# A sandwich of eight sublayers on one core: another order in the ternary MLP, and in the state-space sublayer whole PSUM banks per level, a written-out loop, and no filler products

## The chip, the cores and the metric

The program runs on one core of a Trainium2 chip. The metric is the device time in microseconds (us) of one execution. Below, TensorE is PE, its weight loads PEld, VectorE DVE, ScalarE ACT, GpSimd POOL and SyncE SP, as in the profile.

## The reference

Four layers, each of two sublayers, are applied to x of shape (8, 512, 256). Every sublayer is wrapped in two layer norms: `x = x + norm(sublayer(norm(x)))`. The change touches the second and the third of the eight. The second is an MLP with ternary weights:

```python
h = gelu(einsum('bsd,fd->bsf', x, ternary(W1)) + b1)   # 256 -> 1024
out = einsum('bsf,df->bsd', h, ternary(W2)) + b2        # 1024 -> 256
```

The third is a state-space scan with 8 heads, 64 states and 64 values per head, over 512 steps:

```python
dt = softplus(dt_proj + dt_bias)
dA = exp(A * dt);  dB = B_proj * dt
h_t = dA_t * h_{t-1} + dB_t (outer) x_t      # x_t: silu of a causal convolution
y_t = C_t . h_t
out = ((y + D * x_heads) * silu(z)) @ W_out.T
```

## The kernel before, in words

Sublayers follow one another, and in each a loop runs over the 8 batch rows ("batches" below). Every engine has its own instruction stream in a fixed order, and semaphores tie the streams together. x stays in SBUF. Next weights are loaded by SP one sublayer ahead.

**MLP (`gelu_mlp`).** A batch is cut into 8 blocks f of 128 hidden rows. Call F_f the first product of block f (L929: 4 matmuls of 512 columns into bank `psH[f % 4]`), S_f the second product (L938: 8 matmuls of 256 columns, accumulated over f in the two banks `psO`), and T the 8 transposes of the next batch's normalised x (L132). Between F_f and S_f stand, for each f: the Gelu on ACT (L912), its rounded copy `h_hi` on ACT (L915), and the remainder `h_lo` on DVE (L827), here lo_f. S_f waits for lo_f. PE's order before is F0 F1 F2, then F_f S_(f-3) in turn, with T ahead of S3, and S5 S6 S7 at the end with nothing between them. Before the next batch's F0, ACT rounds the turned x (L904) and DVE forms its remainder (`rest_of_x`, L822). DVE also takes the finished product out of `psO` (`take_output`, L834), computes statistics of the next input (L107) and of the last output (L180), and normalises both (L120, L191). Each normalisation waits for an inverse square root on POOL (L125, L200).

**State space (`state_space`).** A chunk is 64 steps. Within a chunk the decays are built up over six levels L of a binary tree. At level L, PE (`level`, L1605, halves k = 0 and 1 of 64 records each in the trace) forms small products into four banks `psL`, of which half of the columns are used. DVE multiplies C (`update`, L1291) and POOL multiplies B (`update`, L1415) by decay totals for the next level, and DVE copies the new products under a mask into `SD` (`place`, L1302: 2 copies of 256 columns per half, so 4 per level). Level L of PE waits for both updates and for the placing of level L-1 of the same half.

After the levels, B is turned back (`turn_inputs`, L1614), the chunk states are formed (`states`, L1627 on PE, L1312 to L1319 on DVE), products within chunks (`intra`, L1642) and between chunks (`inter`, L1658) go into the banks Y, and DVE adds them to the skip term (`add_skip`, L1325). Around these stand the projections of the next batch (`rows`, L1544: the parts B, X, C) and its step sizes: dt is computed on DVE, turned on PE (L1573), rounded on ACT, and spread over partitions by four products with a one-hot matrix (`spread_steps`, L1588). ACT copies each spread (L1495, `dtb`) and takes the exponential (L1496, `dA`). From the four `dA` DVE forms the totals (L1265) and then convolves the new x (L1272, L1276). The spreads and rows alternate between two banks, and a spread waits until ACT has emptied the bank two uses before.

`keep_busy` (L1579) are products into `psY` that nothing reads: 3 ahead of the spreads and 2 ahead of the third and of the fourth.

PE's loop over batches is a hardware loop of 7 passes and one written-out last batch.

## Time and profile before

| | us |
|---|---|
| median of 3 runs | 2406.39 (2405.6 to 2409.78) |
| the profiled execution | 2415.68 |
| its span, first to last instruction | 2414.0 |
| PE busy (share of the span) | 2175.8 (90%) |
| DVE busy | 1712.4 (71%) |
| ACT busy | 1057.8 (44%) |
| POOL busy | 963.8 (40%) |
| mean granted TensorE clock | 0.954 |

Times in the trace count from the span's start. The MLP runs from about 231 to 410 us, the state-space sublayer from about 411 to 1080 us. An engine that is busy 90% of the span is not the limit in every stretch: what counts in a stretch is the wait that ends last there. The clock column is 1.00 at 2.4 GHz and 0.50 at 1.2 GHz.

### The profile page before, as it was taken

What the parts mean: (1) busy time and instruction counts of PE and PEld (TensorE: products, weight loads), DVE (VectorE), ACT (ScalarE), POOL (GpSimd) and SP (SyncE); (2) the same over time, 40 slices, a digit from 0 to 9 for tenths busy, and PEclk for the clock granted to TensorE, in tenths of its full rate; (3) what the DMA queues carried; (4) which work ended last, traced back from release to release, by engine and by line L of the source; (5) the groups of instructions that cost most, each with busy time, mean ns of one, the idle gap of its engine ahead of it and who ended that gap; (6) DMA issues with size and microseconds to landing.
All of it is one profiled execution on the core that took longest, in us unless ns stands there. A gap on an engine that the chain in (4) does not pass through costs nothing. (4 is left out here: it accounts for less than half of the span.)

```text
span 2414.0 us, 55160 instructions
## 1 busy us (share of the span) xinstructions
PE 2175.8 (90%) x20916; PEld 1487.9 (62%) x20916; DVE 1712.4 (71%) x3765; ACT 1057.8 (44%) x1655; POOL 963.8 (40%) x849
## 2 busy tenths in 40 slices
PE   7998888899999999988889999979899999989995
PEld 5776777466656665666544544547566666666663
DVE  4666777667887788768868878779655555546887
ACT  3444554444333433325356666655233333333331
POOL 0211223545654564553412223234566555550111
PEclk9998898999999999989989999989999999999998
DMA  4001000000000000000000000010100000000000
GB/s 133 1 0 52 1 0 14 2 2 3 3 2 2 2 2 2 2 3 22 13 1 1 0 0 0 1 40 1 35 1 0 0 0 0 0 1 9 17 17 26
DMA packets 21603, 24.88 MB, mean 10 GB/s; under 512 B 3649, under 2 KB 20033, under 8 KB 21185
## 3 DMA queue, kind: packets, MB, share of 16 engines
q1 hardware_dynamic: 21440, 22.50, 2.9%
q8 instruction: 129, 2.11, 0.4%
q14 instruction: 34, 0.27, 0.0%
HBM read 18.30 MB, written 4.19 MB: 9 GB/s over the span
## 5 line engine op out<-in xcount | busy, mean ns | idle before, releaser
L2038 DVE TENSOR_SCALAR l_wts<-l_psS,l_k_norm 128x384 f32<-128x384 f32 (+3 forms) x512 | 242.9, 544 | 73.9 <-PE l_psS L2308 73.5
L200 POOL TENSOR_TENSOR out_rs<-out_ve,minus_half 128x4 f32<-128x4 f32 x64 | 70.7, 1104 | 476.8 <-DVE out_ve L185 476.7
L1544 PE MATMUL l_psT<-l_xnT,arena 128*128 128x512 f32 x512 | 233.7, 604 | 0.0
L2573 POOL TENSOR_TENSOR l_kv_lo<-l_kv,l_kv_hi 128x1024 fp32r<-128x1024 f32 x64 | 152.1, 2381 | 121.3 <-ACT l_kv_hi L2623 121.3
L125 POOL TENSOR_TENSOR in_rs<-in_ve,minus_half 128x4 f32<-128x4 f32 x64 | 73.6, 1150 | 263.9 <-DVE in_ve L112 263.8
L2197 ACT ACTIVATE l_wts<-l_wts,l_decay 128x1280 f32<-128x1280 f32 x128 | 166.3, 1360 | 6.8 <-DVE l_wts L2038 6.8
L1544 PEld LDWEIGHTS l_psT<-l_xnT,arena 128*128 128x128 f32 x512 | 95.1, 192 | 106.9 <-issue 93.6
L2104 POOL TENSOR_SCALAR_AFFINE_SELECT l_wts<-l_wts 128x512 f32<-128x512 f32 (+1 forms) x93 | 70.6, 789 | 186.7 <-ACT l_wts L2197 186.7
L207 POOL TENSOR_TENSOR x<-x,l_out_y 128x256 f32 (+1 forms) x172 | 129.3, 781 | 29.5 <-DVE l_out_y L191 29.5
L1605 PEld LDWEIGHTS l_psL<-l_Ct,l_Bt 64*64 64x64 f32 x6144 | 102.0, 136 | 55.6 <-issue 51.8
L2623 ACT CAST l_kv_hi<-l_kv 128x1024 fp32r<-128x1024 f32 x64 | 67.0, 1046 | 150.6 <-DVE l_kv L2496 149.9
L1605 PE MATMUL l_psL<-l_Ct,l_Bt 64*64 64x32 f32 x6144 | 109.4, 222 | 23.8 <-issue 10.0
L120 DVE TENSOR_SCALAR xn<-x,in_mv,in_rs 128x256 f32 (+1 forms) x224 | 100.3, 511 | 36.7 <-POOL in_rs L125 36.2
L1415 POOL TENSOR_TENSOR l_Bt<-l_Bt,l_tot 128x512 f32<-128x512 f32 x80 | 115.8, 1466 | 19.4 <-PE l_psL L1605 18.5
L2305 PE MATMUL l_psS<-l_q,l_kz 32*128 32x512 f32 (+3 forms) x1024 | 99.0, 478 | 22.7 <-DVE l_wts L2038 22.7
L1083 PE MATMUL l_psH<-l_xnT,arena 128*128 128x512 f32 x256 | 117.9, 592 | 1.2 <-ACT l_xnT L139 1.2
L1091 PE MATMUL l_psO<-arena,l_h 128*128 128x256 f32 x512 | 118.3, 379 | 0.0
L2719 PE MATMUL l_psC<-arena,l_headsT 128*128 128x256 f32 x512 | 116.2, 380 | 0.0
L1091 PEld LDWEIGHTS l_psO<-arena,l_h 128*128 128x128 f32 x512 | 96.5, 190 | 30.6 <-issue 19.8
L191 DVE TENSOR_SCALAR l_out_y<-o,out_mv,out_rs 128x256 f32<-128x256 f32 x172 | 88.9, 579 | 31.1 <-POOL out_rs L200 31.1
L2719 PEld LDWEIGHTS l_psC<-arena,l_headsT 128*128 128x128 f32 x512 | 94.9, 190 | 11.6
L180 DVE BATCH_NORM_STATS2 out_st<-o 128x6 f32<-128x256 f32 x256 | 89.5, 413 | 16.0 <-PEq L2429 13.0
(316 smaller groups left out, 5380.0 us busy)
## 6 DMA issues: line engine op xcount, KB each, us to landing
x<-x_dram SPq DMA_DIRECT2D x8, 512.0 KB, 7.2
arena<-l_W_dram SPq DMA_DIRECT2D x4, 1024.0 KB, 9.3
out_dram<-x SPq DMA_DIRECT2D x8, 512.0 KB, 2.9
arena<-l_W_in_dram SPq DMA_DIRECT2D x1, 2056.0 KB, 8.3
arena<-l_W_V_dram SPq DMA_DIRECT2D x1, 1024.0 KB, 5.8
arena<-l_W_O_dram SPq DMA_DIRECT2D x1, 1024.0 KB, 7.7
arena<-l_Wq_dram SPq DMA_DIRECT2D x2, 256.0 KB, 3.5
arena<-l_Wk_dram SPq DMA_DIRECT2D x2, 256.0 KB, 4.0
```

What stands on the lines that cost most here:

```text
L120: ve.tensor_scalar(self.xn[:, t:t + 1, :], self.x_tile(n, t), self.mv[:, t, 0:1], self.rs[:, t:t + 1], ALU.subtract, ALU.mult).then_inc(se ...
L207: self.nc.gpsimd.tensor_tensor(xt, xt, self.y[:, t:t + 1, :], ALU.add).then_inc(self.added, 1)
L1083: mm = nc.tensor.matmul(psH[f % HB][:, :], W1[:, c, f * P:(f + 1) * P], xnT[:, c, 1:T + 1], start=c == 0, stop=c == EC - 1)
L1091: mm = nc.tensor.matmul(half_bank(t), h[:, f, t * P:(t + 1) * P], W2[:, f, :], start=f == 0 and t % 2 == 0, stop=f == FT - 1, skip_group_c ...
L1415: gp.tensor_tensor(b, b, t[:, :, :, 1:2].to_broadcast([P, 2, T // (2 * m), m]), ALU.mult).then_inc(b_ready, 1)
L1544: mm = te.matmul(ps[:, :], w["W_in"][:, c, cols:cols + P], xnT[:, c, 1:T + 1], start=c == 0, stop=c == EC - 1)
L1605: mm = te.matmul(psL[2 * k + b][hf * DS:(hf + 1) * DS, at:at + 32], Bt[r, p, t:t + DS], late, start=True, stop=True, skip_group_check=True)
L2038: ins = ve.tensor_scalar(wts[:, f, 4 * par + k, cols(t)], psS[n % RING][:, T_COL[t][0] - first:T_COL[t][0] - first + T_COL[t][1]], k_norm[ ...
L2197: sc.activation(v, v, ACT.Exp, scale=decay[:, h:h + 1]).then_inc(exp_ready, 1)
L2305: mm = te.matmul(ps, lhs[slot, f, t * P:(t + 1) * P], q[slot, f, 0:n], start=t == REGIONS[j][0], stop=False, skip_group_check=True)
L2573: nc.gpsimd.tensor_tensor(kv_lo[t % 3][:, half, :, :], kv[n % 2][:, :, :], kv_hi[t % 3][:, half, :, :].bitcast(F32), ALU.subtract).then_in ...
L2719: mm = nc.tensor.matmul(psC[t][:, 0:E], headsT[:, t % 2, k, :], W_O[:, k, :], start=k == 0, stop=k == 7)
```

## The change

In the MLP, PE's order becomes, per batch i: F0, S6 of batch i-1, F1, S7 of i-1, F2, F3, S0, F4, S1, F5, T, S2, F6, F7, S3, S4, S5. The last two second products of a batch thus stand among the first products of the next. DVE computes the next input's statistics first in a batch, takes the output after lo_1, and forms the next remainder of x ahead of lo_7. In the state-space sublayer, a level writes whole banks, three pairs of banks take turns by level, and `place` copies once per level and bank, 512 columns each, after both updates. `keep_busy` is gone. The spreads stand behind `intra(i, 0)` and `intra(i, 1)`, two each, and all X rows behind them. PE's loop is written out 8 times.

```diff
@@ gelu_mlp, DVE
             def body(i, before, more):
-                if before:
-                    take_output(i - 1)
+                if more:
+                    a.statistics(eng, i + 1)
                 rest_of_h(i, 0)
                 rest_of_h(i, 1)
-                if more:
-                    a.statistics(eng, i + 1)
+                if before:
+                    take_output(i - 1)
                 rest_of_h(i, 2)
...
-                for f in range(5, FT):
+                for f in range(5, FT - 1):
                     rest_of_h(i, f)
                 if more:
                     rest_of_x(i + 1)
+                rest_of_h(i, FT - 1)
@@ gelu_mlp, PE
-            def body(i, more):
+            def body(i, before, more):
                 eng.wait_ge(x_ready, i * EC + EC)
-                for f in range(FT + AHEAD):
...
+                first_product(i, 0)
+                if before:
+                    second_product(i - 1, FT - 2)
+                first_product(i, 1)
+                if before:
+                    second_product(i - 1, FT - 1).then_inc(o_psum, 1)
+                first_product(i, 2)
+                first_product(i, 3)
+                eng.wait_ge(o_taken, i * 2 + 2)
+                eng.wait_ge(w_ready, 3)
+                second_product(i, 0)
+                eng.wait_ge(w_ready, 2)
+                first_product(i, 4)
+                second_product(i, 1)
+                first_product(i, 5)
+                if more:
+                    a.tensor(eng, i + 1)
+                second_product(i, 2)
+                first_product(i, 6)
+                eng.wait_ge(act_ready, i * FT + FT - HB)
+                first_product(i, 7)
+                eng.wait_ge(w_ready, 4)
+                for f in range(3, FT - 2):
+                    second_product(i, f)
@@ state_space, DVE
-            def place(i, L, k):
+            def place(i, L):
...
+                if L:
+                    wait_apart(g, eng, placed, i * 12 + 2 * L)
                 for b in range(2):
-                    data = psL[2 * k + b][:, 0:256].rearrange("p (a j m) -> p a j m", a=8, m=m)
+                    data = level_banks[L % 3][b][:, :].rearrange("p (a j m) -> p a j m", a=16, m=m)
...
                     for k in range(2):
                         update(i, L, k)
-                        place(i, L - 1, k)
+                    place(i, L - 1)
@@ state_space, PE
-            def keep_busy(count):
-                for _ in range(count):
-                    te.matmul(psY[0][:, :], w["W_in"][:, 0, 0:P], w["W_in"][:, 0, 0:512], start=True, stop=True)
...
-                    eng.wait_ge(placed, i * 24 + 4 * (L - 1) + 2 * k + 2)
+                if L >= 3:
+                    eng.wait_ge(placed, i * 12 + 2 * (L - 3) + 2)
...
                 states(i)
-                if more:
-                    spread_steps(i + 1)
-                    for j in range(2):
-                        rows(front(i + 1, X + j), X + j, j * P)
                 intra(i, 0)
+                if more:
+                    spread_steps(i + 1, 0, 2)
                 intra(i, 1)
                 if more:
-                    for j in range(2, NPAIR):
+                    spread_steps(i + 1, 2, NPAIR)
+                    for j in range(NPAIR):
                         rows(front(i + 1, X + j), X + j, j * P)
...
-            each_batch(eng, body)
+            for i in range(NB):
+                body(i, i < NB - 1)
```

How the rows move, at three places. First, DVE in the loop body of the MLP; before, from its head (`l_h_lo` rows are lo_f, `o<-l_psO` is the taken output):

```order
L834 TENSOR_TENSOR o<-l_psO,arena 128x512 x2
L827 TENSOR_TENSOR l_h_lo<-l_h_act,l_h_hi 128x512
...
L107 BN_STATS in_st<-x 128x6
...
L120 TENSOR_SCALAR xn<-x,in_mv,in_rs 128x256 x4
...
L827 TENSOR_TENSOR l_h_lo<-l_h_act,l_h_hi 128x512
L821 ISA
L822 TENSOR_TENSOR l_x_lo<-l_psT,l_x_hi 128x512
L821 REGISTER_ALU
L822 TENSOR_TENSOR l_x_lo<-l_psT,l_x_hi 128x512
L876 REGISTER_ALU
L876 COMPARE_AND_BRANCH
```

The same loop body now:

```order
L107 ISA
L107 BN_STATS in_st<-x 128x6
...
L826 TENSOR_TENSOR l_h_lo<-l_h_act,l_h_hi 128x512
L211 ISA
L833 TENSOR_TENSOR o<-l_psO,arena 128x512 x2
...
L821 TENSOR_TENSOR l_x_lo<-l_psT,l_x_hi 128x512
L825 REGISTER_ALU
L826 TENSOR_TENSOR l_h_lo<-l_h_act,l_h_hi 128x512
L875 REGISTER_ALU
L875 COMPARE_AND_BRANCH
```

The taking of the output moved from the head to behind two remainders, the statistics moved to the head, and one remainder moved behind that of x.

Second, PE in the state-space loop between the chunk states and the rows of X, before (`l_psY<-arena` are the filler products, `l_onehot_r` the spreads, `l_SD` the products within chunks):

```order
L1627 MATMUL l_psL<-l_xt,l_x_pad 64x64 x56
L1579 MATMUL l_psY<-arena 128x512 x3
L1583 REGISTER_ALU
L1537 REGISTER_ALU
L1588 MATMUL l_psT<-l_dt_parts,l_onehot_r 128x512
...
L1579 MATMUL l_psY<-arena 128x512 x2
L1537 REGISTER_ALU
L1588 MATMUL l_psT<-l_dt_parts,l_onehot_r 128x512
L1537 REGISTER_ALU
L1544 MATMUL l_psT<-l_xnT,arena 128x512 x2
...
L1642 MATMUL l_psY<-l_SD,l_xt 64x64 x32
```

The same place now, in one of the written-out batches:

```order
L1638 MATMUL l_psL<-l_xt,l_x_pad 64x64 x56
L1653 MATMUL l_psY<-l_SD,l_xt 64x64 x32
L1598 MATMUL l_psT<-l_dt_parts,l_onehot_r 128x512 x2
L1653 MATMUL l_psL<-l_SD,l_xt 64x64 x32
L1598 MATMUL l_psT<-l_dt_parts,l_onehot_r 128x512 x2
L1562 MATMUL l_psT<-l_xnT,arena 128x512 x8
L1669 MATMUL l_psY<-l_Ct,l_h 64x64 x28
```

The filler is gone, the products within chunks took places ahead of the X rows, and the register instructions of the loop are gone.

Third, DVE at the first level of a state-space batch, before and then now (`l_Ct` are the updates of C, `l_SD` the masked copies):

```order
L1284 TENSOR_TENSOR l_Ct<-l_Ct,l_dA 128x1024 x2
L1291 TENSOR_TENSOR l_Ct<-l_Ct,l_dA 128x512
L1302 COPY_PREDICATED l_SD<-arena,l_psL 128x256 x2
L1291 TENSOR_TENSOR l_Ct<-l_Ct,l_dA 128x512
L1302 COPY_PREDICATED l_SD<-arena,l_psL 128x256 x2
L1291 TENSOR_TENSOR l_Ct<-l_Ct,l_tot 128x256x2
```

```order
L1300 TENSOR_TENSOR l_Ct<-l_Ct,l_dA 128x1024 x2
L1307 TENSOR_TENSOR l_Ct<-l_Ct,l_dA 128x512 x2
L1320 COPY_PREDICATED l_SD<-arena,l_psL 128x512 x2
L1307 TENSOR_TENSOR l_Ct<-l_Ct,l_tot 128x256x2 x2
L1320 COPY_PREDICATED l_SD<-arena,l_psL 128x256x2 x2
```

The two updates now stand together, and half as many copies, each twice as long, follow them.

## Rows read from the trace of the kernel before

**Rows 1.** PE's timeline in the MLP (start, us, engine, line, operation, idle before).

```profile
300.81 0.39 PE L938 MATMUL l_psO<-l_tern,l_h_hi 128*128 128x256 f32 x1 [3.02 <-DVE l_h_lo L827]
...
305.27 0.39 PE L929 MATMUL l_psH<-l_x_hi,l_tern 128*128 128x512 f32 x1
...
309.00 0.28 PE L938 MATMUL l_psO<-l_tern,l_h_hi 128*128 128x256 f32 x1
...
309.95 0.40 PE L929 MATMUL l_psH<-l_x_hi,l_tern 128*128 128x512 f32 x1
```

**Rows 2.** One stretch of the MLP: busy PE, PEld, DVE, ACT, POOL, then the clock.

```profile
300.90:304.40 3.50, 3.50 (x18) 3.50 (x19) 2.79 (x4) 0.00 (x0) 0.44 (x1) 0.54 0.00 0
```

**Rows 3.** DVE's timeline over one batch of the MLP.

```profile
305.58 1.29 DVE L834 TENSOR_TENSOR o<-l_psO,arena 128x512 f32<-128x512 f32 x2 [1.89 <-PE l_psO L938]
307.77 0.69 DVE L827 TENSOR_TENSOR l_h_lo<-l_h_act,l_h_hi 128x512 fp32r<-128x512 f32 x1 [0.90 <-ACT l_h_hi L915]
309.01 0.69 DVE L827 TENSOR_TENSOR l_h_lo<-l_h_act,l_h_hi 128x512 fp32r<-128x512 f32 x1 [0.55 <-ACT l_h_hi L915]
309.62 1.40 DVE L107 BATCH_NORM_STATS2 in_st<-x 128x6 f32 x4
...
311.44 0.69 DVE L827 TENSOR_TENSOR l_h_lo<-l_h_act,l_h_hi 128x512 fp32r<-128x512 f32 x1
313.04 1.38 DVE L120 TENSOR_SCALAR xn<-x,in_mv,in_rs 128x256 f32 x4 [0.91 <-POOL in_rs L125]
...
318.35 2.20 DVE L191 TENSOR_SCALAR l_out_y<-o,out_mv,out_rs 128x256 f32<-128x256 f32 x4 [0.90 <-POOL out_rs L200]
...
326.48 1.29 DVE L834 TENSOR_TENSOR o<-l_psO,arena 128x512 f32<-128x512 f32 x2 [1.86 <-PE l_psO L938]
```

**Rows 4.** PE's timeline around the spreads of a state-space batch.

```profile
666.51 2.84 PE L1579 MATMUL l_psY<-arena 128*128 128x512 f32 x6
...
672.60 0.50 PE L1588 MATMUL l_psT<-l_dt_parts,l_onehot_r 128*128 128x512 f32 x1 [0.73 <-ACT l_dA L1496]
...
674.88 3.60 PE L1544 MATMUL l_psT<-l_xnT,arena 128*128 128x512 f32 x8
678.41 1.16 PE L1642 MATMUL l_psY<-l_SD,l_xt 64*64 64x64 f32 x64
```

**Rows 5.** ACT's timeline there, the fourth spread.

```profile
675.16 0.58 ACT L1495 COPY l_dtb<-l_psT 128x512 f32<-128x512 f32 x1 [0.48 <-PE l_psT L1588]
```

**Rows 6.** DVE's timeline there.

```profile
668.51 0.68 DVE L1255 TENSOR_TENSOR l_dt_parts<-l_dtT,l_dt_parts 8x512 fp32r<-8x512 f32 x1
...
676.36 1.88 DVE L1265 TENSOR_TENSOR l_tot<-l_dA 128x1024 f32<-128x1024 f32 x1 [3.66 <-ACT l_dA L1496]
...
686.04 1.29 DVE L1325 TENSOR_TENSOR l_skip<-l_psY,l_skip 128x512 f32<-128x512 f32 x2 [0.88 <-PE l_psY L1658]
```

**Rows 7.** Stretches of the state-space sublayer, columns as in Rows 2.

```profile
734.80:738.00 3.20, 3.08 (x15) 3.09 (x16) 2.46 (x2) 1.40 (x3) 2.45 (x2) 0.50 0.00 0
...
1049.00:1052.40 3.40, 2.28 (x103) 2.08 (x96) 2.21 (x5) 0.17 (x1) 3.40 (x5) 0.96 0.02 5
1052.40:1055.60 3.20, 3.20 (x23) 2.51 (x21) 1.08 (x3) 1.76 (x3) 3.20 (x3) 0.51 0.00 0
```

**Rows 8.** DVE's timeline in the levels.

```profile
710.31 0.69 DVE L1291 TENSOR_TENSOR l_Ct<-l_Ct,l_tot 128x512 f32<-128x512 f32 x1
...
712.00 1.69 DVE L1291 TENSOR_TENSOR l_Ct<-l_Ct,l_tot 128x512 f32<-128x512 f32 x1
...
716.57 0.75 DVE L1302 COPY_PREDICATED l_SD<-arena,l_psL 128x256 f32<-128x256 uint32 x2
```

**Rows 9.** PE's timeline in the levels.

```profile
622.87 0.47 PE L1605 MATMUL l_psL<-l_Ct,l_Bt 64*64 64x32 f32 x17 [1.31 <-issue]
...
704.81 0.47 PE L1605 MATMUL l_psL<-l_Ct,l_Bt 64*64 64x32 f32 x17 [1.38 <-issue]
...
724.02 2.22 PE L1605 MATMUL l_psL<-l_Ct,l_Bt 64*64 64x32 f32 x128 [1.06 <-POOL l_Bt L1415]
```

More of the change, by code:

```diff
@@ L942, in second_product @@
                 return mm
-            def body(i, more):
+            def body(i, before, more):
                 eng.wait_ge(x_ready, i * EC + EC)
-                for f in range(FT + AHEAD):
-                    if f == FT // 2:
-                        eng.wait_ge(w_ready, 2)
-                    if f < FT:
-                        first_product(i, f)
-                    if f == FT - 2 and more:
-                        a.tensor(eng, i + 1)
-                    if f == AHEAD:
-                        eng.wait_ge(w_ready, 4)
-                        eng.wait_ge(o_taken, i * 2 + 2)
-                    if f >= AHEAD:
-                        mm = second_product(i, f - AHEAD)
-                mm.then_inc(o_psum, 1)
+                first_product(i, 0)
[22 more added lines that the diff above has]
+                    second_product(i, f)
             a.tensor(eng, 0)
@@ L966, in _ @@
             eng.wait_ge(w_ready, 1)
-            each_batch(eng, body)
+            body(0, False, True)
+            with eng.Fori(1, NB - 1) as i:
+                body(i, True, True)
+            body(NB - 1, True, False)
+            second_product(NB - 1, FT - 2)
+            second_product(NB - 1, FT - 1).then_inc(o_psum, 1)
 def spiking_mlp(nc, g, tag, w):
@@ L1161, in state_space @@
         Y = [psY, psL[0:2]]
+        level_banks = [psL[0:2], psL[2:4], psY]
         const = s.sem(tag + "const")
@@ L1292, in update @@
                                  ALU.mult).then_inc(c_ready, 1)
[L1294 removed]
+            def place(i, L):
                 m = 1 << L
                 mask = w["masks"][:, L * 32:(L + 1) * 32].bitcast(mybir.dt.uint32)
[L1297 to L1298 removed]
+                mask = mask.rearrange("p (j m) -> p j m", m=m).unsqueeze(1).to_broadcast([P, 16, 32 // m, m])
+                wait_apart(g, eng, l_psum, i * 12 + 2 * L + 2)
+                if L:
+                    wait_apart(g, eng, placed, i * 12 + 2 * L)
                 for b in range(2):
[L1300 to L1301 removed]
+                    out = SD[:, b, :, :, :].rearrange("p a q (j e m) -> p (a q) j e m", e=2, m=m)
+                    data = level_banks[L % 3][b][:, :].rearrange("p (a j m) -> p a j m", a=16, m=m)
                     ve.copy_predicated(out[:, :, :, 1, :], mask, data).then_inc(placed, 1)
@@ L1574, in turn_steps, with spread_steps @@
                 mm.then_inc(filled, 1)
-            def keep_busy(count):
-                for _ in range(count):
-                    te.matmul(psY[0][:, :], w["W_in"][:, 0, 0:P], w["W_in"][:, 0, 0:512], start=True, stop=True)
-            def spread_steps(n):
-                keep_busy(3)
+            def spread_steps(n, first, end):
                 eng.wait_ge(dt_hi, n + 1)
                 eng.wait_ge(dt_lo, n + 1)
-                for p in range(NPAIR):
-                    if p >= 2:
-                        keep_busy(2)
+                for p in range(first, end):
                     te.matmul(bank(front(n, DTB + p), DTB + p)[:, :], onehot[:, p * P:(p + 1) * P], dt_parts[:, :],
@@ L1598, in level @@
                     for q in range(TT):
-                        at = ((p % 2) * TT + q) * 32
+                        at = (p * TT + q) * 32
                         for b in range(2):
@@ L1610, in turn_inputs @@
                 eng.wait_ge(b_ready, i * 12 + 12)
-                eng.wait_ge(placed, i * 24 + 24)
+                eng.wait_ge(placed, i * 12 + 12)
                 for q in range(TT):
@@ L1726, in _ @@
             eng.wait_ge(const, 7)
-            spread_steps(0)
+            spread_steps(0, 0, NPAIR)
             for j in range(NPAIR):
```

13 lines of the change are left out of this document (4 added, 9 removed).

## The prediction

> **What bounds the kernel now.** I first read the page: PE is busy 90% of the span, so PE's stretches come first. Then I read the waits and the timeline of each engine inside one batch of the two changed sublayers, and last the granted clock in short stretches.
>
> In the MLP a batch takes 326.48 - 305.58 = 20.90 us [rows 3]. PE stands still for 3.02 us of it, ahead of S5, waiting for a remainder on DVE [rows 1]. Right behind that stall the clock is 0.54 [rows 2], and the last three second products take 305.27 - 300.81 = 4.46 us, where one takes 309.95 - 309.00 = 0.95 us elsewhere [rows 1]. That is 4.46 - 3 x 0.95 = 1.6 us lost to the clock. PE's own work is thus 20.90 - 3.02 - 1.6 = 16.3 us. DVE waits five times in a batch: 0.90, 0.55, 0.91, 0.90 and 1.86, together 5.12 us, so its work is 15.8 us [rows 3]. Neither engine is the limit by its work. PE waits for DVE at the end of a batch, and then DVE waits for PE, because the output can be taken only after S7. That mutual wait is what bounds this sublayer.
>
> In the state-space sublayer a batch takes 704.81 - 622.87 = 81.9 us [rows 9]. From 676.36 on [rows 6] DVE works nearly without a pause through totals, convolution, skip and levels. Before that it waits 3.66 us for the exponentials on ACT. PE is filled by the products nobody reads in the same place [rows 4]. So the chain is: dt remainder on DVE (ends 669.19), spreads, four exponentials on ACT, totals, convolution, skip, the updates of the levels, and from the levels through POOL back to PE, which at level 4 waits 1.06 us for POOL [rows 9].
>
> **The change, part by part: the MLP.** S6 and S7 of a batch now stand among the next batch's first products, so PE has work while DVE finishes lo_6 and lo_7. I follow DVE, which carries the larger number of waits, from F0 of a batch. F0 can start when the remainder of x is done. DVE then does lo_7 (about 0.65) and the input statistics (311.44 - 309.62 = 1.82), and is at 2.5 us after F0. lo_0 began 307.77 - 305.27 = 2.50 us after F0 [rows 1, 3], so it comes just in time and ends at 3.2. F1 now starts after F0 and S6, 0.93 + 0.95 = 1.88 us after F0 (F0's 0.93 is a quarter of 309.00 - 305.27), so lo_1 starts at 1.88 + 2.50 = 4.4: a wait of 1.2. The output is taken next, S7 being long done. The input's normalisation no longer waits 0.91 for POOL, since two remainders and the taking stand in between. The wait of 0.90 ahead of the output's normalisation stays, since only lo_4 stands between. A batch then takes 15.8 + 1.2 + 0.9 = 17.9 us, against PE's 16.3, so PE idles in two short pieces and no long one. The saving is 3.0 us in each of seven batches: **-21 us**. Bounds: nothing waits and PE's 16.3 decides, 7 x 4.6 = -32; or the four waits other than the one for S7 remain (3.3), 19.1 us, 7 x 1.8 = -13. I take the middle, because each wait was placed by its own rows.
>
> **The filler products and the spreads.** Ahead of the spreads the three filler products end at 669.35 [rows 4], the dt remainder at 669.19 [rows 6]: at most 0.2 us. The third spread waits for the first exponential as before [rows 4]. The fourth stood behind two filler products, and ACT waited 0.48 for it [rows 5]: the totals start 0.5 earlier. The X rows follow in one piece (678.41 - 674.88 = 3.53 for two), without the products within chunks between them, so the products between chunks come 2.2 earlier and DVE's wait of 0.88 ahead of the skip [rows 6] would go: at full clock -1.4 us a batch.
>
> But the filler also kept PE at work. From 666.5 to 674.9, 8.4 us, PE now has only two products within chunks of 1.1 each and four spreads, some 3.2 us. In this trace, level products with a gap, 2.28 us busy of 3.4, were followed by a stretch at 0.51, and the transposes at 734.8 ran at 0.50 behind small products [rows 7]. So I expect 1.2 GHz when the X rows begin. The half-rate stretches in these rows last 3.2 to 3.5 us, which costs PE 1.7. The second X tile then comes at about 680.7 (674.9 + 3.5 + 1.7, and 0.6 for the copy), where DVE is through with the totals at about 679.8 (they start at 675.9, the first takes 1.88 [rows 6] and each next about half of the one before, an estimate of 3.9 in all): a wait of 0.9 that takes the place of the one removed. Net: -0.5 + 0.9 - 0.9, and some of the skip's wait stays; I take -0.3 a batch, between -1.4 (full clock) and +1.4 (two such stretches in a row).
> The page "TensorE: Matmul & The Clock Gate" of the Trainium skill, section "Why this matters for your kernels", asks to leave no idle gaps between bursts of matmuls, since the clock then drops back to half. It speaks against removing the filler. By it the sum is the one made here; by the row of full clock alone it would be 7 x 1.1 = 8 us lower.
>
> **Levels, banks, loop.** The second update of C no longer stands behind two copies. At level 2 it ran beside POOL's own multiply and took 1.69, where the first took 0.69 [rows 8]; moved forward, it falls into POOL's inverse root: -1.0 us a batch. Two copies of 256 columns take 0.75 [rows 8]; half as many of twice the length save between nothing and 6 x 0.75 = 4.5 us (if only the count mattered). The copy of 512 columns is not in the trace; an update of 512 takes 0.69 [rows 8], about two short copies, so I take nothing. The wait of a level for the placing of the level before goes, but PE had its projections to do there, and its one real wait at level 4 is for POOL. In each pass of the loop PE stops about 1.3 us in level 0 with 17 records left and nothing that releases it [rows 9]. Written out, the branch is gone, and I expect the stop to go too. It is hidden: PE reaches level 4 earlier and waits for POOL longer. So **-1.3 x 7 = -9 us**.
> "Runtime: NRT & Kernel Launch", section "Instruction fetch mechanics", in the Trainium skill says that a taken branch breaks the sequential fetch of instructions. By it the stop of each pass disappears; were it on the path, the sum would be 6 x 1.3 = 8 us lower.
>
> Before the first batch the filler is gone too, with X and C rows right behind: **+2 us** for the clock.
>
> **Sum.** -21 - 9 + 2 = -28 us. The profiled execution took 2415.7, so its like would take 2387.7; it stands 9.3 above the median of the runs, and 2406.4 - 28 gives **2378**.
>
> **The rivals.**
> *The clock holds* in the spreads: -2.4 instead of -1.3 a batch and nothing at the start, -21 - 17 = -38: 2368. Against it are rows 7.
> *The loop's stop was on the path*: 8 more, -36: 2370. For it speaks that PE is without a pause from level 0 to level 3; against it PE's wait at level 4.
> *The MLP keeps more of its waits* (19.1 a batch): -13 - 7 = -20: 2386. For it: DVE and PE are within 0.5 us of each other, and any lateness passes from one to the other.
> *Slower:* the clock stays at half through all four X rows. They take 14.1 instead of 7.1 us (2 x 3.53 [rows 4]), so what DVE waits for at the skip comes 7.1 - 2.2 = 4.9 later than at 686.04, less 1.0 from the levels: 7 x 3.9 = +27, less 21: +6, or 2412. It decides from 3.0 net a batch on, where it eats the MLP's gain. Against it: X rows are dense, and the half-rate stretches that dense work followed ended within 3.5 us [rows 2, 7].
>
> **How the numbers follow.** Forecast 0.55, clock holds 0.12, loop's stop 0.10, MLP waits 0.18, slower 0.05. The range 2362 to 2392 takes in the first three rivals and the bounds of the MLP (-32 and -13), and leaves out the slower one and the tails. A measurement here tells about 0.2% (4.8 us) from no change: faster 0.92, same 0.03, slower 0.05, the middle one from the tail of the MLP rival.
>
> **What would show it.** In the new trace: the MLP's batch near 17.9 us, no stall of 3 us ahead of S5, the clock 1.00 throughout the loop, DVE waiting about 1.2 ahead of lo_1. In the state-space sublayer: batches near 80.6 us, clock about 0.5 somewhere between 670 and 680 of a batch, a wait of DVE for the second X tile, no stop in level 0, and a longer wait for POOL at level 4. I am wrong if the MLP's batch stays above 19 us, if the clock in the spreads is 1.00, or if a state-space batch is longer than 81.9 us.

## The result, and the profile of the changed kernel

| | before | after |
|---|---|---|
| median on one chip (5 runs each) | 2409.78 us | 2424.21 us (2423.23 to 2434.2) |
| ratio, 95% interval | | 1.0059 (1.0034 to 1.0084) |
| profiled execution, span | 2415.68, 2414.0 | 2423.23, 2421.5 |
| mean granted clock | 0.954 | 0.939 |

The change made the kernel 0.6% slower, where 1.2% faster was forecast. The MLP did what was forecast, and the state-space sublayer lost more than the MLP won.

The MLP first. DVE's timeline over one batch of the loop, after:

```profile
292.93 1.39 DVE L107 BATCH_NORM_STATS2 in_st<-x 128x6 f32 x4
...
295.07 0.69 DVE L826 TENSOR_TENSOR l_h_lo<-l_h_act,l_h_hi 128x512 fp32r<-128x512 f32 x1 [0.26 <-ACT l_h_hi L914]
296.96 0.69 DVE L826 TENSOR_TENSOR l_h_lo<-l_h_act,l_h_hi 128x512 fp32r<-128x512 f32 x1 [1.20 <-ACT l_h_hi L914]
297.57 1.28 DVE L833 TENSOR_TENSOR o<-l_psO,arena 128x512 f32<-128x512 f32 x2
...
304.89 2.24 DVE L191 TENSOR_SCALAR l_out_y<-o,out_mv,out_rs 128x256 f32<-128x256 f32 x4 [0.90 <-POOL out_rs L200]
...
311.15 1.39 DVE L107 BATCH_NORM_STATS2 in_st<-x 128x6 f32 x4
```

From statistics to statistics a batch takes 311.15 - 292.93 = 18.22 us, against 20.90 in [rows 3]. Of DVE's five waits the 0.90 ahead of the output's normalisation is left, and a new one of 1.20 stands ahead of lo_1. PE's row for the same batch (its busy time first, the clock behind POOL's):

```profile
292.40:310.70 18.30, 16.50 (x105) 14.48 (x105) 15.75 (x40) 12.56 (x20) 5.80 (x6) 1.00 0.00 0
```

The state-space sublayer is where the time went. These are means over six batches, worked out from the starts of PE's pieces in its timelines of both kernels. Between the levels stand, among others, the gates (8 projection products each behind levels 0 and 1) and, behind level 5, the raw steps (the small products for the next step sizes):

| piece of a batch, us | before | after |
|---|---|---|
| turning of B and C to the end of the states | 13.4 | 13.8 |
| spreads, X rows, products within chunks | 17.7 | 17.1 |
| products between chunks, C rows, output | 17.5 | 17.4 |
| levels and what stands between them | 30.9 | **35.5** |
| raw steps to the next turning | 2.3 | 3.1 |
| batch | 81.9 | 86.9 |

The levels make +4.6 of the +5.0. Of these, +1.6 lie ahead of level 4, which starts 23.9 us after level 0 in place of 22.3, and +3.0 from there to the raw steps (11.5 in place of 8.6). PE's timeline from level 1 of one batch on, after. It is one of the two longest batches, with 12.9 us behind the start of level 4, where the six have 9.6 to 12.9:

```profile
866.40 2.07 PE L1616 MATMUL l_psL<-l_Ct,l_Bt 64*64 64x32 f32 x128
868.40 3.70 PE L1562 MATMUL l_psT<-l_xnT,arena 128*128 128x512 f32 x8
872.60 2.39 PE L1616 MATMUL l_psY<-l_Ct,l_Bt 64*64 64x32 f32 x128 [0.50 <-POOL l_Bt L1433]
...
877.88 2.27 PE L1616 MATMUL l_psL<-l_Ct,l_Bt 64*64 64x32 f32 x128 [0.97 <-DVE l_Ct L1307]
...
884.57 3.08 PE L1616 MATMUL l_psL<-l_Ct,l_Bt 64*64 64x32 f32 x128 [2.51 <-POOL l_Bt L1433]
```

The stop in level 0 is gone, but waits of 0.50 and 0.97 have come ahead of levels 2 and 3, and the wait of 1.06 ahead of level 4 in [rows 9] is now 2.51. Behind it the clock falls. Stretches from level 4 on, after:

```profile
884.60:887.60 3.00, 2.98 (x129) 2.80 (x129) 3.00 (x5) 0.00 (x0) 3.00 (x4) 0.67 0.02 5
887.60:894.00 6.40, 5.68 (x32) 4.62 (x29) 3.89 (x4) 2.51 (x5) 5.03 (x4) 0.50 0.00 0
894.00:901.00 7.00, 7.00 (x146) 6.93 (x146) 3.49 (x4) 0.90 (x2) 4.82 (x4) 0.50 0.01 2
```

Within level 4 the clock falls (0.67 over the stretch), and PE works at 1.2 GHz through both sets of transposes, level 5 and the raw steps.

Why POOL is late is read on DVE and POOL at level 2 and 3 of the same batch, after:

```profile
871.31 2.47 DVE L1320 COPY_PREDICATED l_SD<-arena,l_psL 128x512 f32<-128x512 uint32 x2
873.57 3.03 DVE L191 TENSOR_SCALAR o<-o,out_mv,out_rs 128x256 f32<-128x256 f32 x4
876.52 2.34 DVE L1307 TENSOR_TENSOR l_Ct<-l_Ct,l_tot 128x512 f32<-128x512 f32 x2
...
881.70 0.17 DVE L112 TENSOR_SCALAR in_ve<-in_mv 128x4 f32<-128x4 f32 x1
```

```profile
871.02 2.78 POOL L1433 TENSOR_TENSOR l_Bt<-l_Bt,l_tot 128x512 f32<-128x512 f32 x2
873.99 2.46 POOL L1433 TENSOR_TENSOR l_Bt<-l_Bt,l_tot 128x512 f32<-128x512 f32 x2 [0.18 <-POOL l_Bt L1433]
876.41 1.90 POOL L207 TENSOR_TENSOR x<-x,o 128x256 f32 x2
881.95 1.50 POOL L125 TENSOR_TENSOR in_rs<-in_ve,minus_half 128x4 f32<-128x4 f32 x1 [3.63 <-DVE in_ve L112]
883.43 2.24 POOL L1433 TENSOR_TENSOR l_Bt<-l_Bt,l_tot 128x512 f32<-128x512 f32 x2
```

POOL's update for level 4 (883.43) stands behind `in_rs`, which waits 3.63 us for DVE's statistics. DVE's statistics come 21.0 us after level 0 in place of 18.9. The largest part of that is its normalisation, which took 3.03 us with POOL's update of Bt running beside it. In the kernel before, the same four pieces fell into a gap of POOL's and took 1.34 us. DVE's timeline of the kernel before at that place, and POOL's below it:

```profile
714.71 1.34 DVE L191 TENSOR_SCALAR o<-o,out_mv,out_rs 128x256 f32<-128x256 f32 x4
```

```profile
711.86 2.98 POOL L1415 TENSOR_TENSOR l_Bt<-l_Bt,l_tot 128x512 f32<-128x512 f32 x2
716.03 3.20 POOL L1415 TENSOR_TENSOR l_Bt<-l_Bt,l_tot 128x512 f32<-128x512 f32 x2 [1.19 <-PE l_psL L1605]
```

### The profile page after: what moved, and what is told of

Same layout as the page of the kernel before. It is cut to its first block and busy times, and to the rows that moved or that the text cites. A ratio compares the mean times of both kernels' runs of the same rounds, so it can differ in the third digit from the quotient of the medians.

```text
span 2421.5 us, 54311 instructions
## 1 busy us (share of the span) xinstructions
PE 2153.1 (89%) x20804; PEld 1479.1 (61%) x20804; DVE 1730.4 (71%) x3669; ACT 1059.0 (44%) x1655; POOL 955.0 (39%) x849
## 5 line engine op out<-in xcount | busy, mean ns | idle before, releaser
L1562 PE MATMUL l_psT<-l_xnT,arena 128*128 128x512 f32 x512 | 249.7, 641 | 2.9 <-ACT l_dA L1514 2.9
L1562 PEld LDWEIGHTS l_psT<-l_xnT,arena 128*128 128x128 f32 x512 | 102.6, 208 | 124.2 <-issue 113.9
L1433 POOL TENSOR_TENSOR l_Bt<-l_Bt,l_tot 128x512 f32<-128x512 f32 x80 | 103.6, 1311 | 25.6 <-PE l_psY L1616 20.0
L191 DVE TENSOR_SCALAR l_out_y<-o,out_mv,out_rs 128x256 f32<-128x256 f32 x172 | 88.6, 577 | 31.1 <-POOL out_rs L200 31.1
L1307 DVE TENSOR_TENSOR l_Ct<-l_Ct,l_tot 128x512 f32<-128x512 f32 x80 | 83.0, 1068 | 31.9 <-PE l_psY L1616 27.3
L180 DVE BATCH_NORM_STATS2 out_st<-o 128x6 f32<-128x256 f32 x256 | 89.4, 412 | 16.0 <-PEq L2440 13.0
L1292 DVE SCALAR_TENSOR_TENSOR l_xs<-l_x_pad,arena,l_xs 128x512 f32<-128x512 f32 x96 | 100.4, 1112 | 0.0
```

Source lines behind the costliest of these rows:

```text
L1292: ve.scalar_tensor_tensor(xs[:, j, :], x_pad[:, j, k:k + T], w["conv_w"][:, j * TAPS + k:j * TAPS + k + 1], xs[:, j, :], ALU.mult, ALU.add ...
L1433: gp.tensor_tensor(b, b, t[:, :, :, 1:2].to_broadcast([P, 2, T // (2 * m), m]), ALU.mult).then_inc(b_ready, 1)
L1562: mm = te.matmul(ps[:, :], w["W_in"][:, c, cols:cols + P], xnT[:, c, 1:T + 1], start=c == 0, stop=c == EC - 1)
```

## The experiments

Each ran beside the kernel before on its chip; the ratio is to those runs. "Levels" and "batch" are means as in the table above (for e6, e15, e16 of the five batches that follow a jump). They come from the one execution that was profiled, and an execution need not be like the median: those of e2 and e12 took 2399.79 and 2391.59 us, at the low end of their runs, that of e11 2420.63, the longest of its ten.

| kernel | median us | ratio (95%) | levels | batch |
|---|---|---|---|---|
| e1 MLP alone | 2418.44 | 1.0041 (1.0024 to 1.0058) | 35.1 | 86.7 |
| e2 + new spreads | 2411.51 | 1.0016 (0.9989 to 1.0043) | 34.0 | 84.2 |
| e3 after, in a loop | 2439.32 | 1.0110 (1.0058 to 1.0163) | 37.9 | 89.4 |
| e4 after + filler at level 4 | 2422.58 | 1.0053 (1.0036 to 1.0071) | 34.1 | 85.6 |
| e5 e1 + code moved | 2395.78 | 0.9924 (0.9901 to 0.9948) | 30.9 | 81.8 |
| e6 e1, jump ahead of C rows | 2435.90 | 1.0091 (1.0062 to 1.0119) | 33.1 | 90.4 |
| e7 e1, written out | 2405.51 | 0.9977 (0.9959 to 0.9994) | 32.6 | 83.9 |
| e8 after, old levels | 2406.53 | 0.9976 (0.9965 to 0.9987) | 33.3 | 84.3 |
| e9 before + code moved | 2449.35 | 1.0161 (1.0137 to 1.0185) | 34.7 | 85.4 |
| e10 e2 + code moved | 2392.12 | 0.9918 (0.9902 to 0.9935) | 31.3 | 81.2 |
| e11 after, `in_rs` later | 2413.40 | 0.9999 (0.9985 to 1.0013) | 32.9 | 85.1 |
| e12 e10, `in_rs` later | 2402.72 | 0.9958 (0.9944 to 0.9973) | 32.1 | 81.9 |
| e13 after + delay | 2429.13 | 1.0069 (1.0042 to 1.0095) | 34.7 | 86.4 |
| e14 e8 + delay | 2396.38 | 0.9944 (0.9926 to 0.9962) | 30.9 | 82.4 |
| e15 e6, code moved | 2442.89 | 1.0147 (1.0104 to 1.0190) | 34.7 | 92.1 |
| e16 e1, jump behind C rows | 2416.44 | 1.0004 (0.9988 to 1.0019) | 33.0 | 85.4 |
| e17 e14 in the loop of e16 | 2391.47 | 0.9896 (0.9874 to 0.9918) | 31.1 | 82.8 |

Four theories stood at the start of the first four: LEVELS (the loss is made in the levels, by the order of the copies and by POOL), SPREADS (by the missing filler), CODE (by written-out code), and that the MLP has no part in it.

**e1, the MLP's hunks alone.** 

> The new ternary MLP (its TensorE and VectorE order) with the state-space layer of before. All theories agree here, it sizes the first term: in the trace after, the MLP's end moved from 418.0 to 394.6 us, so about -23 us, a time near 2384 us. If the loss were also caused by the MLP (a different offset with which the state-space layer is entered), it would be nearer 2400.

It was slower than before, which no theory had said. The MLP's gain was there, but the batches of a layer in which no line had changed took 86.7 us. PE's timeline of e1 at level 0, and the clock in these stretches:

```profile
692.71 0.30 PE L1620 MATMUL l_psL<-l_Ct,l_Bt 64*64 64x32 f32 x5
695.90 3.62 PE L1620 MATMUL l_psL<-l_Ct,l_Bt 64*64 64x32 f32 x123 [2.89 <-issue]
699.45 4.92 PE L1559 MATMUL l_psT<-l_xnT,arena 128*128 128x512 f32 x8
```

```profile
695.90:699.50 3.60, 3.60 (x124) 3.53 (x123) 1.55 (x1) 1.19 (x2) 1.50 (x1) 0.50 0.02 5
699.50:704.30 4.80, 4.80 (x9) 1.89 (x8) 4.80 (x12) 0.60 (x1) 1.70 (x1) 0.75 0.01 3
704.30:706.50 2.20, 2.20 (x130) 2.12 (x129) 1.30 (x7) 0.60 (x1) 1.70 (x2) 1.00 0.00 0
```

The stop that [rows 9] show with 17 records left (1.38 us, nothing releases it) now stands with 123 left and takes 2.89. Behind it the clock is 0.50, so level 0 takes 3.62 and the gates 4.92 us.

**e2, e1 plus the new spreads.**

```diff
-                    spread_steps(i + 1)
-                    for j in range(2):
-                        rows(front(i + 1, X + j), X + j, j * P)
                 intra(i, 0)
+                    spread_steps(i + 1, 0, 2)
```

> The kernel of e1 plus the new place of the spreads (products within chunks between them, no products that nobody reads, all four X tiles behind them); levels, banks, copies and the loop stay as before. Theory LEVELS (the loss arises in the six levels: TensorE waits 2.5 us ahead of level 4 for GpSimd's update of Bt, then runs at half clock): 0 to -0.6 us a batch against e1, 2379 to 2385 us. Theory SPREADS (missing filler, half clock in the X rows): up to +4.7 us a batch, 2400 to 2417 us.

The spreads cost nothing (SPREADS falls): the piece with the spreads takes 16.7 us, where e1 has 17.9. But the stop too lies elsewhere, at 109 left and 1.45 to 2.55 us long, so the whole time says little of the spreads.

**e3, the kernel after with its loop kept** (`each_batch(eng, body)` in place of the `for`).

> The kernel after with one thing undone: TensorE's state-space body stands in a loop again instead of written out. Theory CODE (the written-out code makes TensorE stop to fetch instructions): the batches fall back to about 82 us, a time near 2390 us. Theory LEVELS: the stop inside level 0 (1.4 us) returns, the wait ahead of level 4 stays at 1 us or more; within 10 us of the kernel after, 2412 to 2430 us.

CODE does not explain the loss: in a loop the kernel is slower still, with stops at 109 left of 1.1 to 2.6 us and further ones at level 4. Written out it is not wholly free of such stops either. In two of the six batches of the kernel after, 1.05 and 0.95 us stand within level 5 with nothing that releases them.

**e4, filler ahead of level 4.**

```diff
+                    if L == 4:
+                        eng.wait_ge(placed, i * 12 + 6)
+                        for _ in range(5):
+                            te.matmul(psY[0][:, :], w["W_in"][:, 0, 0:P], w["W_in"][:, 0, 0:512], start=True, stop=True)
```

> The kernel after plus five products that nobody reads (128x512, into the bank of level 2 and 5 once its copy is done) ahead of level 4 in each batch, where TensorE idles 2.5 us. It separates the wait from what the clock does behind it. Theory LEVELS with the clock: the granted clock stays 1.00 through level 4, the transposes, level 5 and the raw steps; these took 3.08+3.76+1.94+3.64+3.58 us at 0.50 and 2.3+2.2+1.1+2.2+2.0 us at 1.00, so 3 to 6 us a batch less, 2385 to 2403 us. If only the wait itself counts, or the loss is elsewhere (SPREADS, CODE): within 5 us of the kernel after, 2418 to 2428 us.

Its five products took 4.45 us, longer than the wait of 2.51 that they fill, so level 4 came 1.7 us later in most batches (25.6 in place of 23.9 us after level 0), and the batch was still 1.3 us shorter: level 4 took 2.07, the transposes 2.2, level 5 2.07 and the raw steps 1.95 us, the times of full clock. From the start of level 4 to the raw steps that makes 8.4 us in the mean, against 11.5. So the clock behind the wait is a cost of its own, of some 3 us a batch.

The stop behind the loop's jump was now the question. Theory JUMP: its length hangs on where the loop's code lies in memory, which the MLP's new code had moved.

**e5, e1 with eleven small products ahead of the loop.**

```diff
+            for _ in range(11):
+                te.matmul(psL[0][:, 0:32], w["W_in"][:, 0, 0:P], w["W_in"][:, 0, 0:32], start=True, stop=True)
```

> The kernel of e1 plus eleven small products on TensorE (128x32, read by nobody, once, ahead of the state-space loop), which move the loop's code 44 instructions further. In e1 TensorE stops 2.6 to 2.9 us behind the loop's jump after 5 products of level 0; before, with the same loop, 1.1 to 1.5 us after 111 products. Theory JUMP (a stop ends some 3.2 us behind the jump, the products that TensorE has up to a fixed place in memory come off it, and behind a long stop the clock is half): 256 instructions are 128 products, so the stop moves from product 5 to product 111, falls to 1.1 to 1.5 us, the gates behind it go from 4.9 back to 3.7 us, a batch from 86.7 to about 82 us, the time from 2418 to about 2387 us. Theory OFFSET (the layer is slower since it begins 23 us earlier, beside other transfers): no change, 2412 to 2424 us.

JUMP held. PE's timeline of e5:

```profile
686.58 1.88 PE L1620 MATMUL l_psL<-l_Ct,l_Bt 64*64 64x32 f32 x110
689.45 0.48 PE L1620 MATMUL l_psL<-l_Ct,l_Bt 64*64 64x32 f32 x18 [0.99 <-issue]
689.86 3.70 PE L1559 MATMUL l_psT<-l_xnT,arena 128*128 128x512 f32 x8
```

More work made the kernel 0.9924 / 1.0041 = 1.2% faster than e1. The stop moved to 18 left and fell to 1.0 us, and the gates took 3.70 again. The page "Runtime: NRT & Kernel Launch" of the Trainium skill, section "Instruction fetch mechanics", says that instructions are fetched in blocks of 256, and that a jump breaks the fetch. The trace agrees: the stop stood behind 5 products, 44 instructions at two a product (a weight load and a matmul) are 22 back and a block is 128 on, which makes 111, and 110 were there.

**e6, the jump ahead of the C rows**, the order of the work unchanged.

```diff
+            body(0, True)
+            with eng.Fori(1, NB - 1) as i:
+                tail(i - 1, True)
+                body(i, True)
```

> The kernel of e1 with the loop cut at another place: TensorE jumps ahead of the C rows (16 products of 0.45 us, 7.1 us) instead of ahead of level 0 (128 products in 2.2 us); the order of the work is the same. Theory JUMP: the fetch lies beside the C rows, the stop in level 0 goes, level 0 to level 1 falls from 11.6 to 5.9 us; DVE and GpSimd then set level 2 and take part of it back, a batch 80.6 to 82 us, 2376 to 2388 us. Theory OFFSET: 2412 to 2424 us.

The stop went from level 0, but it came back longer at the jump. PE's timeline of e6:

```profile
586.16 1.80 PE L1673 MATMUL l_psL<-l_Ct,l_h 64*64 64x64 f32 x56
591.75 8.62 PE L1559 MATMUL l_psT<-l_xnT,arena 128*128 128x512 f32 x16 [3.79 <-issue]
```

**e7, e1 with the old state-space body written out** (the `for` of the change in place of the loop).

> The kernel of e1 with TensorE's old state-space body written out for all eight batches, so without the jump: the new MLP and the writing out, but old spreads, banks and copies. Theory JUMP: like e6, 2376 to 2388 us. If written-out code stops TensorE by itself (theory CODE), or if a level 0 without a stop is what sets VectorE's and GpSimd's work on top of each other ahead of level 4 (theory COLLISION), it is as slow as the kernel after in the levels: lev0 to raw 34 us or more, 2400 to 2420 us.

Neither: without the jump the levels still took 32.6 us, 1.7 more than with e5's stop of 1 us in them. DVE's four pieces of normalisation took 52.0 us over the run in place of e5's 40.9, and DVE's late copies hold up level 3 by up to 2.1 us. So COLLISION (a PE that is too early puts POOL's updates beside DVE's work) gets its first support.

**e8, the kernel after with the old levels** (half banks, a copy after each update).

> The kernel after with the levels alone undone: half banks, and copies after each update, as before; new MLP, new spreads, written out. The difference to the kernel after is the price of the whole banks with both updates ahead of the copies. Theory LEVELS (their new order makes the 2.5 us wait ahead of level 4 and the half clock behind it): the wait there 1 us, lev0 to raw 30 to 31 us, 2372 to 2385 us. Theory COLLISION: no gain by it, 2412 to 2428 us.

The new levels cost 1.0059 - 0.9976 = +0.8%, some 20 us, the largest loss of all. But levels of 33.3 us show that LEVELS is not all: the rest of it is e7's. PE's timeline of e8 at levels 3 and 4, and DVE's normalisation in the same batch:

```profile
702.54 2.41 PE L1612 MATMUL l_psL<-l_Ct,l_Bt 64*64 64x32 f32 x128 [2.12 <-DVE l_SD L1317]
...
708.49 2.24 PE L1612 MATMUL l_psL<-l_Ct,l_Bt 64*64 64x32 f32 x128 [1.62 <-POOL l_Bt L1430]
```

```profile
697.07 3.57 DVE L191 TENSOR_SCALAR o<-o,out_mv,out_rs 128x256 f32<-128x256 f32 x4
```

The normalisation is as slow here as in the kernel after, and DVE's statistics come as late (20.8 us after level 0, 21.0 after). Level 4 even starts 0.3 us later than after (24.2 and 23.9). What differs lies behind that start: 9.1 us to the raw steps, where the kernel after takes 11.5. In e8 the longest wait, 2.12 us, stands ahead of level 3, for a copy of DVE's. Five of the six batches have it. The clock behind it stayed at 1.00 in two, as here, and fell to 0.50 in three, but there the slow products mostly took the place of the 1.62 us that PE else waits for POOL ahead of level 4. From level 4 to the raw steps e8 had a clock of 0.85 to 1.00. In the kernel after, some 2.5 us stand ahead of level 4 in five of the six batches, and in these the clock from there to the raw steps was 0.54 to 0.84. The clock behind level 4 is thus nearly all that the new levels cost. Which part of them does it (the whole banks, the three pairs of banks, or both updates ahead of the copies) was not tested apart.

**e9, the kernel before with fifty-three small products** ahead of its loop (as e5, 53 for 11).

> The kernel before with one addition: fifty-three small products on TensorE (128x32, read by nobody, run once, ahead of the state-space loop, beside a wait of 5.6 us for VectorE). They move the loop's code 212 instructions further, so that TensorE meets the border in level 0 after 5 products in place of 111. Theory JUMP: the stop behind the jump grows from 1.1 to 1.5 us to 2.6 to 2.9 us, the 123 products and the gates behind it run at half clock, a batch takes 86.7 in place of 81.9 us: 2430 to 2445 us, without a line of the layer changed. Theory OFFSET (only the new MLP, by its earlier end or its waits, makes the layer slow): 2407 to 2415 us.

JUMP again, in the kernel before itself. PE's timeline of e9:

```profile
717.21 0.31 PE L1605 MATMUL l_psL<-l_Ct,l_Bt 64*64 64x32 f32 x6
720.25 3.62 PE L1605 MATMUL l_psL<-l_Ct,l_Bt 64*64 64x32 f32 x122 [2.73 <-issue]
```

It is 1.6% slower, more than forecast. The two profiled executions lie 30 us apart. Six batches behind a jump make 6 x 3.5 = 21 us of that, and the first turning of B and C came 9 us later (498.56 in place of 489.32), so the added products were not hidden.

**e10, e2 plus the eleven products of e5.** 

> The kernel of e2 (new MLP, new spreads, old levels, in a loop) plus the eleven small products of e5. In e2 the border comes after 19 products of level 0, with stops of 1.5 to 2.6 us; 44 instructions further it comes after 125. Theory JUMP: stops of 0.5 to 1.3 us at the end of level 0, gates at 3.7 us, batches from 84.3 to some 81 us, 2411 to about 2388 us. If the stop is no matter here: 2405 to 2415 us.

As forecast by JUMP: stops of 0.2 to 1.0 us, 0.9918. Beside e5 (0.9924) the new spreads are worth nothing that can be told.

**e11, the kernel after with POOL's `in_rs` behind the update for level 4.**

```diff
-                    if more and L == 3:
+                    if more and L == 4:
                         a.gpsimd(eng, i + 1)
```

> The kernel after with one step moved on GpSimd: the reciprocal root of the next batch's norm (it waits 3.6 us for VectorE's statistics and takes 1.5 us) stands behind the update of Bt that level 4 needs, not ahead of it. Theory LEVELS (this step holds that update up, TensorE waits 2.5 us for it, and the clock is half from there to the end of the B rows): the wait ahead of level 4 falls below 1 us, level 4 to the turns runs at 1.00, 3 to 5 us a batch less, 2424 to 2390 to 2403 us. If it is VectorE that sets the levels (theory COLLISION: its updates and copies run beside GpSimd's at up to twice their time), the wait returns as one for the update of Ct or at level 5: within 8 us of the kernel after, 2415 to 2430 us.

Between the two theories: 0.9999, some 14 us better than after. The wait ahead of level 4 fell from 2.51 to 0.67, and one for DVE came at level 5. PE's timeline of e11:

```profile
719.15 2.07 PE L1616 MATMUL l_psL<-l_Ct,l_Bt 64*64 64x32 f32 x128 [0.67 <-DVE l_Ct L1307]
...
726.68 3.86 PE L1616 MATMUL l_psY<-l_Ct,l_Bt 64*64 64x32 f32 x128 [1.27 <-DVE l_Ct L1307]
```

Level 5 and the raw steps behind that wait ran at 0.50 in this batch, so only part of the clock's price came back.

**e12, e10 with the same step moved.** 

> The kernel of e10 with GpSimd's step of e11 moved as well. In the old levels TensorE waits 1.06 us ahead of level 4 for that update, and the clock stays 1.00. Theory LEVELS: 0.5 to 1 us a batch less than e10, some 5 us, about 2383 us. Theory COLLISION: the same as e10 or slower, since VectorE's normalising then waits for the step: 2386 to 2396 us.

Slower than e10, as COLLISION said: in the old levels DVE then sets them. Its updates with a level's factors take 1095 ns in the mean in place of 950, and PE waits for its copies by up to 0.9 us.

**e13 and e14, a delay in level 0**, in the kernel after and in e8.

```diff
                     for k in range(2):
+                        if L == 0 and k == 1:
+                            for cols in (512, 256):
+                                te.matmul(psY[0][:, 0:cols], w["W_in"][:, 0, 0:P], w["W_in"][:, 0, 0:cols], start=True, stop=True)
                         level(i, L, k)
```

> The kernel after plus two products that nobody reads (128x512 and 128x256, some 1.3 us) between the halves of level 0 in every batch, about where TensorE stopped before. It adds 9 us of work to TensorE's path over seven batches. Theory COLLISION (TensorE too early puts GpSimd's updates of Bt beside VectorE's normalising and updates of Ct, each then at up to twice its time): VectorE's normalising at level 2 falls from 3.0 towards 1.3 us, level 4 starts no later than the 23.9 us after level 0 that it does now, and a batch takes 1 to 3 us less: 2402 to 2417 us. If the order of the copies alone makes the loss: the delay adds, 2428 to 2436 us.

> The kernel of e8 (new MLP, new spreads, written out, old levels) plus the same two products in level 0. Theory COLLISION: levels as with the stop (7, 13, 17, 22, 28.5 us in place of 5.7, 11.3, 18.0, 24.5, 31), lev0 to raw 30.6 to 31.5 in place of 33.5 us, a batch 2 to 3 us less: 2406 to 2386 to 2394 us, like e10. Else 2407 to 2416 us.

In the old levels a delay of 1.56 us, useless work on PE, made the batch 2.0 us shorter and the kernel 0.3% faster (0.9976 to 0.9944, the intervals do not touch). DVE's timeline of e14 shows why, with POOL's below it:

```profile
692.77 1.34 DVE L191 TENSOR_SCALAR o<-o,out_mv,out_rs 128x256 f32<-128x256 f32 x4
694.03 0.68 DVE L1306 TENSOR_TENSOR l_Ct<-l_Ct,l_tot 128x512 f32<-128x512 f32 x1
```

```profile
691.16 1.74 POOL L1430 TENSOR_TENSOR l_Bt<-l_Bt,l_tot 128x512 f32<-128x512 f32 x1
693.89 3.39 POOL L1430 TENSOR_TENSOR l_Bt<-l_Bt,l_tot 128x512 f32<-128x512 f32 x2 [0.99 <-PE l_psL L1612]
```

The normalisation is back in POOL's gap. In the kernel after, the delay helped nothing: the normalisation fell to 2.19 us, but two updates in one piece then ran beside POOL's (2.77 us), and the wait ahead of level 4 stayed at 2.52. So the new order has a price of its own beside that of PE's earliness.

**e15, e6 with eight small products ahead of the loop** (as e5, 8 for 11).

> The kernel of e6 plus eight small products ahead of the loop, which move its code 32 instructions further. In e6 TensorE stops 3.2 to 3.8 us at the jump itself, with no product issued between. If that is since the loop's first instruction stands at a border, so that nothing covers the fetch: the next border is now past the C rows, 7.1 us, which cover it; the stop goes, a batch falls from 90 to 84 us, 2436 to about 2400 us. If the place of the code is no matter there (the stop comes with every jump, and only what TensorE had queued ahead of it hides it): 2428 to 2440 us.

The stop at that jump stayed, 3.3 to 3.6 us: the place of the code is not its cause. A further stop of 0.8 to 1.5 us now stands in level 5, with 11 products left.

**e16, the jump between the C rows and the output** (as e6, at that place).

> The kernel of e1 with the loop cut between the C rows and the out products: ahead of the jump stand 16 products of 0.45 us, behind it 32 of 0.22 us. If slow products on both sides cover the fetch: no stop of over 1 us at the jump or in level 0, and the levels go as in e7 (written out, no stop: 32 to 34 us, with VectorE and GpSimd beside each other), a batch 83 to 85 us, 2400 to 2412 us. If every jump costs its 3 us whatever stands around it: as e6 and e15, 2430 to 2445 us.

PE's timeline of e16 at the jump:

```profile
594.04 7.14 PE L1559 MATMUL l_psT<-l_xnT,arena 128*128 128x512 f32 x16
602.14 7.17 PE L1733 MATMUL l_psT<-arena,l_gate 128*128 128x256 f32 x32 [0.96 <-ACT l_Ct L1515]
```

A gap of 0.9 to 1.2 us is left at the jump (up to 1.5 in e17). The row names ACT, whose copy ended 0.34 us before PE went on, but e7, which has no jump, has no gap at this place. The clock stays up. That is cheaper than e6 by 5 us a batch, and level 0 has no stop.

**e17, e14's kernel in the loop of e16.** 

> The kernel of e14 (new MLP, new spreads, old levels, a delay of 1.3 us in level 0) with the body in a loop that is cut as in e16, in place of written out. If the jump is free there: levels as in e14 (lev0 to raw 30.5 us), a batch 81 to 82.5 us, 2386 to 2398 us. Else 2420 us or more.

The time is as forecast (a batch is 0.3 us above the range), and it is the lowest ratio measured, 0.9896, though its interval overlaps those of e5 and e10.

## Why the prediction was wrong

**The MLP: right, a little too large.** 18.22 us a batch for 17.9 forecast, so 7 x 2.68 = -19 for -21. The wait of 1.2 ahead of lo_1, the 0.90 left and the clock of 1.00 are all there.

**The spreads: right in size, and in part in the reason.** -0.5 a batch for -0.3. The half clock came where I had it: 0.50 between 747 and 750 us of one batch, and the X rows took 8.6 us there, where the two halves took 7.3 before. DVE's wait for the second X tile did not come. The wait of PE ahead of the first spread costs nothing. PE stands still where the filler was, and the spread still starts when DVE's remainder is done, at 743.34 + 0.68 = 744.02 (the row names no releaser):

```profile
744.12 0.70 PE L1598 MATMUL l_psT<-l_dt_parts,l_onehot_r 128*128 128x512 f32 x2 [2.21 <-issue]
...
749.46 8.63 PE L1562 MATMUL l_psT<-l_xnT,arena 128*128 128x512 f32 x16 [0.34 <-ACT l_dA L1514]
```

```profile
743.34 0.68 DVE L1271 TENSOR_TENSOR l_dt_parts<-l_dtT,l_dt_parts 8x512 fp32r<-8x512 f32 x1
```

The +2 us ahead of the first batch was +0.4: from the first raw steps to level 0 it took 39.7 us before and 40.1 after.

**The levels: the step that failed.** A batch was to take 80.6 us and took 86.9. I wrote that the second update of C, moved forward, "falls into POOL's inverse root: -1.0 us a batch". At level 2 it did: two updates take 1.29 us, where [rows 8] had 0.69 and 1.69. But I priced that one place and left all others as they were. After, the two updates of level 1 take 3.93 us (3.49 before), those of level 3 2.34 (1.66), those of level 5 3.04 (2.46), and the normalisation 3.03 (1.34). The copies, which I put at nothing, did not lose: they took 81 us over the run in place of 90. Over the run the updates with a level's factors went from 914 to 1068 ns in the mean on DVE, and on POOL from 1466 to 1311. DVE's groups of before and after, and POOL's below:

```profile
L1291 DVE TENSOR_TENSOR l_Ct<-l_Ct,l_tot 128x512 f32<-128x512 f32 x80 | 73.1, 914 | 26.0 <-PE l_psL L1605 25.8
L1307 DVE TENSOR_TENSOR l_Ct<-l_Ct,l_tot 128x512 f32<-128x512 f32 x80 | 83.0, 1068 | 31.9 <-PE l_psY L1616 27.3 <-PE l_psL L1616 3.4 <-issue 0.4
```

```profile
L1415 POOL TENSOR_TENSOR l_Bt<-l_Bt,l_tot 128x512 f32<-128x512 f32 x80 | 115.8, 1466 | 19.4 <-PE l_psL L1605 18.5
L1433 POOL TENSOR_TENSOR l_Bt<-l_Bt,l_tot 128x512 f32<-128x512 f32 x80 | 103.6, 1311 | 25.6 <-PE l_psY L1616 20.0 <-PE l_psL L1616 4.4 <-POOL l_Bt L1433 1.1
```

What DVE lost, POOL won. DVE is what level 4 waits for, through the statistics that `in_rs` needs. The page "SBUF — State Buffer" of the Trainium skill, section "Who interferes with whom", says that DVE and POOL share a pair of ports as an exclusive lock, that a DVE instruction with two SBUF inputs contends with one of POOL's that reads SBUF, and that, where DVE works in a mode with two ports, whoever issues first has the pair for the whole instruction. The means agree with a lock; which of the two started first was not tested by itself.

DVE's lateness makes the +1.6 us ahead of level 4. Of the +3.0 behind it some 0.3 are the two stops in level 5 (1.05 and 0.95 us), and the rest is the clock, which the sum did not hold (below). e8 keeps the first part and loses most of the second.

**The loop's stop: hidden, I said; it was of use.** I forecast that PE would "reach level 4 earlier and wait for POOL longer", with nothing else moved. e7 against e5 and e14 against e8 show, in the old levels, that an early PE starts POOL's updates beside DVE's normalisation, which costs more than the stop of 1 us. The rival in which the stop was on the path had the wrong sign there. In the new levels a delay gained nothing (e13).

**The clock behind the longer wait** was not in the sum. I did forecast the longer wait, and I had [rows 7] for what follows such a gap, but used them at the spreads alone. e4 shows some 3 us a batch. In e8 a wait of like length costs less, since it stands one level earlier and the slow products behind it run into a wait for POOL.

**The slower rival** came nearest in time (2412), by luck: the X rows took 8.3 to 9.8 us a batch, where it had 14.1. (Its sum also left out the +2 us ahead of the first batch that the forecast holds; with them it is 2414.)

**What no step held:** that new code in the MLP moves the next layer's loop. It cost e1 some 28 us (e1 against e5). The written-out kernel after does not pay it.

The parts in ratios: MLP 0.9924 (e5), writing out +0.0053 (e7, against the loop of e5, whose stop lies as in the kernel before), spreads 0 (e8), levels +0.0083, together 1.0059. The largest, the levels, is nearly all clock behind one long wait; e11 gets 0.6% back by one step of POOL's.

## What to carry to other kernels

Before an engine is made earlier, look at which other engines it releases and what will then run beside what: an update of 0.7 us took up to 1.7 beside POOL's, and in the old levels a useless delay was worth 0.3%, some 8 us. After an edit that changes the code ahead of a loop of small products, look at the stop behind the loop's jump before judging the edit. Of the three places of the jump tried here the one with slow products on both sides had the shortest stop at the same code ahead of it, but alone (e16, 1.0004) it gained less than moving the code did (e5, 0.9924). Where a wait grows beyond what the trace has shown at full clock, price the products behind it at half, and see whether they run into another wait, which hides that price, or not.
